# A two-layer language-model tower on one core: importance steps moved between the embeddings, and one batch's routing moved beside the second attention

### Which function is being tuned?

```
h = emb_weight[ids] + 2 * (lora_A[:, ids].T @ lora_B.T)          # 16 ranks, 256 columns
xn = layernorm(h)
importance = relu(xn @ wi1.T + bi1) @ wi2.T + bi2                  # one number per token
keep the 307 tokens of each batch with the largest importance as keys and values
h = h + sparse_attention(xn);  h = h + moe_8_experts(layernorm(h))
h = h + causal_latent_attention(layernorm(h))                      # 16 heads, 1024 tokens
x = layernorm(h); g = sigmoid(x @ expert_sel.T); top 4 of 32 experts per token
out = h + sum over the 4 of g * (relu(x @ keys[e]) @ values[e])
```

### Which lines change?

1. Embedding: the low-rank columns of a quad's four tiles are copied side by side and turned by one transpose (four before); its four products read 32 rows each at four row offsets, against four stacked copies of `lora_B`.
2. Importance: products and rows of batch 0 run between the embeddings, those of batch 1 right behind quad 3; before, all four came after the whole embedding. In the ranking, two comparisons of a tile (its own block, and all behind it) become one.
3. Second attention: the projection and routing of batch 0 are woven in from unit 4, one step every five entries, and its 32 scatters behind them, one every three entries, in GpSimd's stream. Before, the steps lay in the last unit and the scatters behind the attention.
4. Ending: behind the attention comes batch 1's projection, then the 64 pairs as steps of the ring of all eight PSUM banks, with the routing of batch 1 one step at a time between the first pair steps. Two of eight loads of the experts' weights start before the attention is left, and the copies wait for their part alone.

```diff
+def expert_steps(q):
+    out = [("qt", q + 2)] if q + 2 < len(PAIRS) else []
+    if 0 <= q + 1 < len(PAIRS):
+        out.append(("qu", q + 1))
+    return out + ([("qd", q)] if q >= 0 else [])
+
+def ending():
+    out, rest, done = [("left",)] + project_steps(1), route_steps(1), 0
+    for q in range(-2, len(PAIRS)):
+        for s in expert_steps(q):
+            out += [s] + rest[:1]
+            rest = rest[1:]
+        behind = q - GFIRST[1] - 9
+        if behind >= 0 and behind % 3 == 0 and done < GROUPS[0][1]:
+            out.append(("qc", done))
+            done += 1
+    return out + [("qc", t) for t in range(done, NT)]
...
-        seq1 = weave(seq1, seq1.index(("scores", NU - 1, 0, 0)), 1, project_steps(0) + route_steps(0))
+        seq1 = weave(seq1, seq1.index(("scores", NU // 2, 2, 0)), 5, project_steps(0) + route_steps(0))
+        seq1 = weave(seq1, seq1.index(("xeid", 0)) + 1, 3, [("xsc", 0, t, k) for t in range(8) for k in range(TOP1)])
...
-                 Steps(PLANS[1], [(RING, seq1), (WIDE, [("left",)] + project_steps(1)), ((0, 1), route_steps(1))])]
+                 Steps(PLANS[1], [(RING, seq1), (WIDE, ending())])]
...
 # SyncE
+            sp.wait_ge(vst_in[1], NU)
+            for i in range(8):
+                if i == 2:
+                    sp.wait_ge(dve_left, 5)
+                    sp.wait_ge(act_left, 5)
+                    for q in range(NXG):
+                        load_pair(q)
+                e = slice(i * E1 // 8, (i + 1) * E1 // 8)
+                sp.dma_start(wbig[:, e, :], e_w[:, e, :]).then_inc(wbig_in[i if i < 4 else 2 + i // 2], 16)
...
 # GpSimd, in the second attention's list of steps
+                    elif what == "xsc":
+                        scatter(*i)
...
 # VectorE, the ranking
-                    if t < 7:
-                        nc.vector.tensor_scalar(j[:, hi_:S], row[:, b, hi_:S], me, None, ALU.is_gt, ALU.add,
-                                                accum_out=rkp[:, t, 1:2])
...
-                    nc.vector.tensor_scalar(j[:, lo:hi_], row[:, b, lo:hi_], me, None, ALU.is_gt, ALU.add,
-                                            accum_out=rkp[:, t, 2:3])
+                    nc.vector.tensor_scalar(j[:, lo:S], row[:, b, lo:S], me, None, ALU.is_gt, ALU.add,
+                                            accum_out=rkp[:, t, 1:2])
...
 # ScalarE
+            def lora_columns(c):
+                act.wait_ge(table_in[c], 16 * TQ)
+                nc.scalar.activation(lora_rows[:, c * P:(c + 1) * P].rearrange("p (t r) -> p t r", t=TQ),
+                                     rows[:, c * TQ:(c + 1) * TQ, D + R - 32:D + R], ACT.Copy).then_inc(aT_sb, 1)
                 act.wait_ge(aT_mm, c + 1)
+                nc.scalar.activation(aT[:, c * P:(c + 1) * P], ps[:, 0, 0:P], ACT.Copy).then_inc(aT_sb, 1)
...
+            lora_columns(0)
+            lora_columns(1)
+            ln_scalar(0, 0)
+            lora_columns(2)
+            ln_scalar(0, 1)
+            lora_columns(3)
+            act.wait_ge(w_l0, 16 * 6)
+            hidden_importance(0)
+            hidden_importance(1)
+            ln_sd(0, 2)
+            importance_row(0)
+            importance_row(1)
+            ln_columns(0, 2)
+            ln_scalar(0, 3)
...
+            hidden_importance(2)
+            hidden_importance(3)
+            importance_row(2)
+            importance_row(3)
...
 # TensorE
+            def embed(c):
+                if c:
+                    pe.wait_ge(taken, c)
+                pe.wait_ge(aT_sb, 2 * c + 1)
+                pe.transpose(ps[:, 0, 0:P], lora_rows[:, c * P:(c + 1) * P], ident[:]).then_inc(aT_mm, 1)
+                pe.wait_ge(aT_sb, 2 * c + 2)
+                for t in range(TQ):
+                    mm = pe.matmul(ps[:, t, 0:D], aT[32 * t:32 * t + 32, c * P:(c + 1) * P],
+                                   loraB_sb[32 * t:32 * t + 32, :], start=True, stop=True)
+                mm.then_inc(prod, 1)
...
+            embed(0)
+            embed(1)
+            transposes(0, 0)
+            embed(2)
+            transposes(0, 1)
+            embed(3)
+            pe.wait_ge(w_l0, 16 * 6)
+            hidden(0)
+            hidden(1)
+            importance(0)
+            importance(1)
+            pe.wait_ge(hi_in, 2)
+            transposes(0, 2)
+            pe.wait_ge(imp_in, 2)
+            transposes(0, 3)
+            hidden(2)
+            hidden(3)
+            importance(2)
+            importance(3)
```

More of the change, by code:

```diff
@@ L440, in lm_tower @@
         vst_in = [sem(f"unit_values{l}") for l in range(2)]
-        wbig_in, xs_clear = sem("expert_weights_in"), sem("sorted_rows_cleared")
+        wbig_in, xs_clear = [sem(f"expert_weights_in{i}") for i in range(6)], sem("sorted_rows_cleared")
         hit_in, eidc_in, pos_in = ([sem(f"{n}{l}") for l in range(2)]
@@ L562, in attention_dma @@
                     mrow(v - 1)
-                    if layer == 1:
+                    if layer == 1 and v < 7:
                         clear_rows(v - 2)
+                    if layer == 1 and v == 6:
+                        clear_rows(5)
                 mrow(NU - 1)
@@ L636, in _ @@
             attention_dma(1)
[L639 to L643, removed]
             def load_pair(q):
@@ L649, in load_pair @@
                 if q >= NXG:
-                    sp.wait_ge(x_turned, q - NXG + 1)
+                    sp.wait_ge(mx_mm[1], STEPS[1].where[("qt", q - NXG)][0] + 1)
                 sp.dma_start(xg[:, q % NXG, :, :],
@@ L871, in gather @@
                           .then_inc(yg_in[t % NYG], 16)
[L873 to L876, removed]
+            for t in range(8):
+                for k in range(TOP1):
+                    scatter(1, t, k)
             bank, n = STEPS[1].bank_uses(("xot", 1, 1, KD - 1))
@@ L1134, in keep_values, with expert_weights, combine @@
                     dve.sem_inc(free[bank], 1)
+                def expert_weights(q):
+                    g, j = PAIRS[q]
+                    if j == 0:
+                        bank, n = steps.bank_uses(("xeid", g))
+                        dve.wait_ge(free[bank], n)
+                    if q >= NW:
+                        dve.wait_ge(mx_mm[1], steps.where[("qd", q - NW)][0] + 1)
+                    for i in range(6):
+                        if 4 * (i if i < 4 else 2 * i - 4) <= min(2 * j + 1, E1 - 1):
+                            dve.wait_ge(wbig_in[i], 16 if i < 4 else 32)
+                    for i in range(2):
+                        e = dve.value_load(eidi[0:1, g, 2 * j + i:2 * j + i + 1], min_val=0, max_val=E1 - 1)
+                        ins = nc.vector.tensor_copy(wbuf[:, q % NW, i, :].unsqueeze(1), wbig[:, ds(e, 1), :])
+                    ins.then_inc(w_in, 1)
+                def combine(t):
+                    dve.wait_ge(yg_in[t % NYG], 16 * TOP0 * B + 16 * TOP1 * (t // NYG + 1))
+                    for k in range(TOP1):
+                        ins = nc.vector.scalar_tensor_tensor(h[:, t, :], yg[:, t % NYG, k, :], rx8[:, t, k:k + 1],
+                                                             h[:, t, :], ALU.mult, ALU.add)
+                        if k < TOP1 - 1:
+                            link(ins)
+                    ins.then_inc(combined, 1)
                 nc.vector.memset(r_scan[:, :, 0:16], 0.0)
@@ L1169, in attention_dve @@
                         combine0(*i)
+                    elif what == "qt":
+                        expert_weights(*i)
+                    elif what == "qc":
+                        combine(*i)
                     elif what == "ystat":
@@ L1428, in piece_parts, with expert_columns, expert_relu, expert_result @@
                     act.sem_inc(free[bank], 1)
+                def expert_columns(q, k, bank):
+                    act.wait_ge(mx_mm[1], k + 1)
+                    nc.scalar.activation(xgT[:, q % 2, :, :, :].rearrange("p i k t -> p (i k t)"), ps[:, bank, :],
+                                         ACT.Copy).then_inc(free[bank], 1)
+                def expert_relu(q, k, bank):
+                    act.wait_ge(mx_mm[1], k + 1)
+                    nc.scalar.activation(hT[:, q % 2, :, :].rearrange("p i t -> p (i t)"), ps[:, bank, 0:2 * P],
+                                         ACT.Relu).then_inc(free[bank], 1)
+                def expert_result(q, k, bank):
+                    act.wait_ge(mx_mm[1], k + 1)
+                    if q >= NY:
+                        act.wait_ge(y_out[q % NY], 16 * (q // NY))
+                    nc.scalar.activation(yb[:, q % NY, :, :].rearrange("p i d -> p (i d)"), ps[:, bank, :], ACT.Copy)\
+                      .then_inc(y_in, 1)
+                    act.wait_ge(y_in, q + 1)
+                    act.sem_inc(free[bank], 1)
                 for what, *i, at in steps.all:
@@ L1432, in attention_act @@
                         probs(*i)
+                    elif what == "qt":
+                        expert_columns(*i, *at[:2])
+                    elif what == "qu":
```

(87 more changed lines are left out.)

126 lines of the change are left out of this document (15 added, 111 removed).

### What does the profiler show before the change?

One profiled execution on the slowest core, in us unless ns is written; L12 is line 12 of the kernel. 1 busy time (PEld: TensorE's weight loads), 2 busy tenths in 40 slices (PEclk: granted clock), 3 DMA queues, 4 the chain that ended last, 5 costly groups with the idle time before them and its releaser, 6 DMA issues.

```text
span 1025.7 us, 15931 instructions
## 1 busy us (share of the span) xinstructions
PE 834.1 (81%) x5260; PEld 493.6 (48%) x5260; DVE 655.2 (64%) x1645; ACT 505.6 (49%) x789; POOL 374.1 (36%) x437
## 2 busy tenths in 40 slices
PE   4757889999989876985779999999967399999800
PEld 2424433333556754642334444444543388988700
DVE  2487377777428577788788888888454633346523
ACT  1231236677653587343136666666654156665500
POOL 7681600000005546658112222222116674064165
PEclk9888969999979899998779999999989599999955
DMA  5112762532404244127665666885005799798553
GB/s 144 25 62 52 160 127 41 78 44 42 134 4 166 68 138 129 46 73 137 144 89 125 132 118 123 164 165 144 2 1 198 315 302 293 238 305 277 188 164 102
DMA packets 133104, 134.90 MB, mean 132 GB/s; under 512 B 13936, under 2 KB 116512, under 8 KB 131872
## 3 DMA queue, kind: packets, MB, share of 16 engines
q1 hardware_dynamic: 123920, 107.66, 41.7%
q0 software_dynamic: 9104, 26.23, 8.7%
HBM read 73.92 MB, written 65.82 MB: 136 GB/s over the span
## 4 chain that ended last, share of the span: by engine, by line
PE 61%; DVE 13%; POOL 9%; issue 6%; DMA 5%; ACT 4%; SPq 1%; DVEq 0%; POOLq 0%; ACTq 0%
PE ps L1637 11%; PE ps L1659 10%; PE ps L1620 8%; PE ps L1575 6%; PE ps L1586 5%; POOL sorted_x L787 3%; POOL oN L868 3%; PE ps L1562 3%; DMA ks<-k_parts 2%; PE ps L1760 2%; PE ps L1693 2%; PE ps L1750 2%; PE ps L1647 2%; POOL sorted_x L812 2%; DVE mA L928 1%
## 5 line engine op out<-in xcount | busy, mean ns | idle before, releaser
L1336 ACT ACTIVATE arena<-ps 128x1024 f32<-128x1024 f32 (+5 forms) x288 | 240.6, 881 | 157.5 <-PE ps L1620 156.2
L1659 PE MATMUL ps<-ks,arena 96*128 96x307 bf16 (+4 forms) x640 | 183.0, 335 | 26.8 <-DMA ks<-k_parts 18.6
L1620 PE MATMUL ps<-arena,ks 97*128 97x512 bf16 (+5 forms) x576 | 152.6, 349 | 3.0 <-DMA arena<-mT 2.4
L928 DVE TENSOR_REDUCE mA<-ps 128x1 f32<-128x512 f32 (+3 forms) x216 | 135.4, 665 | 28.8 <-PE ps L1664 19.6
L1637 PE MATMUL ps<-arena 128*32 128x512 f32 (+5 forms) x1152 | 135.4, 542 | 1.9 <-ACT arena L1336 0.6
L1659 PEld LDWEIGHTS ps<-ks,arena 96*128 96x128 bf16 x640 | 57.6, 99 | 152.2 <-issue 46.4
L928 DVE TENSOR_REDUCE mbf<-ps 128x1 bf16<-128x307 f32 x256 | 103.5, 472 | 19.9 <-PE ps L1659 19.2
L1266 DVE COPY tail<-wbig 128x512 f32 x128 | 55.6, 435 | 82.0 <-issue 48.2
L868 POOL DMA_INDIRECT oN<-sorted_y,wk_sb x64 | 61.8, 965 | 95.4 <-DMA sorted_y<-tail 66.1
L754 POOL TENSOR_TENSOR post<-eps 128x1 f32<-128x1 f32 x64 | 12.3, 193 | 195.1 <-ACT arena L1336 195.1
L1575 PE MATMUL ps<-tail 128*128 128x128 f32 x512 | 69.6, 279 | 8.2 <-issue 5.5
(11 more groups left out here) (225 smaller groups left out, 1420.6 us busy)
## 6 DMA issues: line engine op xcount, KB each, us to landing
ks<-sorted_x SPq DMA_DIRECT2D x64, 256.0 KB, 4.0
sorted_y<-tail SPq DMA_DIRECT2D x64, 256.0 KB, 3.1
sorted_x<-wk_sb SPq DMA_DIRECT2D x10, 1280.0 KB, 8.8
arena<-q_parts SPq DMA_DIRECT2D x96, 128.0 KB, 5.0
wbig<-in_e_w SPq DMA_DIRECT2D x8, 1024.0 KB, 16.2
q_parts<-arena SPq DMA_DIRECT2D x16, 384.0 KB, 2.5
ks<-k_parts SPq DMA_DIRECT2D x48, 128.0 KB, 7.3
sorted_x<-wk_sb SPq DMA_DIRECT2D x2, 1792.0 KB, 11.7
```

Source lines behind the costliest of these rows:

```text
L928: nc.vector.tensor_reduce(o, ps[:, bank, 0:per * w].rearrange("p (j k) -> p j k", j=per), AX.X, ALU.max).then_inc(free[bank], 1)
L1336: nc.scalar.activation(pT[0:n, g % 2, 2 * pair:2 * pair + 2, 0:w], ps[0:n, 2 * pair:2 * pair + 2, 0:w], ACT.Exp).then_inc(p_in[layer], 1)
L1620: mm = pe.matmul(ps[0:n, 2 * pair + j, 0:w], ks[0:QROWS + 1, a, hd, c * chunk:c * chunk + n], qs[0:QROWS + 1, a, hd, qh * QW + q0:qh * QW ...
L1659: mm = pe.matmul(ps[:, bank, j * w:(j + 1) * w], qs[0:QROWS, a, hd + j, qt * P:(qt + 1) * P], ks[0:QROWS, a, hd + j, k0:k0 + w], start=(j ...
```

### What were the times without the change?

| what | value |
|---|---|
| median of 3 runs | 1032.11 us |
| the profiled execution, own time | 1027.48 us |
| its span in the trace | 1025.7 us |
| TensorE busy | 834.1 us (81%) |
| VectorE busy | 655.2 us (64%) |
| ScalarE busy | 505.6 us (49%) |
| GpSimd busy | 374.1 us (36%) |
| mean granted TensorE clock | 0.906 |
| chain that ended last | PE 61%, DVE 13%, POOL 9%, issue 6%, DMA 5%, ACT 4% |

### What was expected?

VectorE was taken to bound the start, TensorE (VectorE nearly full) the second attention, and batch 1's routing to hold the ending's pairs; -13 + 3 - 6 = -16 us, from 1032 to 1016 us, between 1000 and 1030.

### Did it help?

Change in run time: +1.1%.

The kernel became slower: the median went from 1033.66 us (1031.95 to 1042.13, 4 runs of before beside it) to 1046.51 us (1040.37 to 1048.54, 4 runs). The ratio is 1.011, with a 95% interval of 1.0064 to 1.0156, so about 11 us of 1034. The two profiled executions differ by more (1027.48 us before, 1048.54 us after): the one lies at the low end of its runs and the other at the high end. Stages are therefore compared by their lengths, each from one profiled execution of a kernel.

What follows compares the result with a forecast made beforehand.

Steps and rivals of the forecast that it cites:

- −13 at the start: Start: batch 0's importance rows between the embeddings close the 12.7 us gap before the ranking almost entirely, about -13 us.
- +3 in the second attention: Second attention: woven routing and scatters load nearly full engines, value products wait for masks; end moves +3 us (-8 to +12).
- −6 at the ending: Ending: the first pair starts after batch 1's projection, some three pairs slip ahead of its rank product; about -6 us.
- takes that idle time away: Second attention: moving batch 0's steps into units 4 and 5 removes TensorE's 8 of 42 us idle in the last unit.
- the faster products help little: Start: faster row-group products gain little, as ScalarE's two importance steps precede quad 2's deviation and delay VectorE's normalization; no size given.
- The strongest way to the other side: Second attention: scatters hold units 6 and 7's masked blocks, routing stalls the maxima: 30 us instead of 3, 1043 us; slower 0.10.

### Why was the prediction wrong?

The forecast was 16 us faster (−13 at the start, +3 in the second attention, −6 at the ending), and the kernel came out about 11 us slower. The two gains did not come, and the loss was over four times its price.

**The main cause.** The kernel is about 11 us slower because units 4 to 7 of the second attention lengthen by 13.0 us (a unit is one batch and four heads, unit 7 the last): from 136.6 us to 149.6 us. The 136.6 us are of the changed kernel with batch 0's routing back in the last unit, its scatters behind the attention, the clears of their slots at their old place and batch 1's routing whole ahead of the pairs; it took 1035.15 us, ratio 1.0009. The units of the kernel before took 135.1 us, and 137.2 with the start alone changed, so the 13.0 are good to some 1.5 us. Of these, 8.8 us come from the 32 scatters in GpSimd's stream: with the scatters behind the attention and the routing still woven into units 4 and 5, they took 140.8 us. The other 4.2 us, good to some 2, come from the routing's place (140.8 against 136.6). The kernel's total time shows the whole (1.011 against 1.0009), but the share of the scatters is read from the units: the totals with and without them (1.011 and 1.007) have overlapping intervals.

**How the scatters cost it.** GpSimd works in program order, a scatter takes 1.3 us of it (0.97 to 1.03 and 0.30 until the next), and the masks of the diagonal stand behind scatters in the same stream. The first scatter waited for its slots until 736.01 us; three scatters then ran ahead of unit 6's first mask (739.76 us), and the value product came at 740.66 us. GpSimd was busy for 27.59 of unit 6's 35.93 us, against 7.17 of 31.72 without scatters. In the changed kernel's waits from 738 to 801 us (us in all, times, the longest; L1623 is the value product, L783 the mask):

```profile
PE ps L1623 <- POOL arena L783: 5.4, 6, 2.4
```

TensorE waited for six masks, 5.4 us in all, and the mean clock granted to it in unit 6 was 0.84 of full speed against 0.95 without the scatters.

**Why the routing's move gained nothing.** The prediction said that moving the steps into units 4 and 5 "takes that idle time away". It moved it. With the routing in the last unit, TensorE was idle for 11.2 of the 136.6 us of these units (busy 125.4); with the routing from unit 4 on, for 16.4 of 140.8 (busy 124.5). Unit 7 fell by 22.8 us, from 48.5 to 25.7, and units 4, 5 and 6 grew by 11.4, 12.4 and 3.2, together 27.0. These units had been full: TensorE busy for 29.58 of 29.81 us, VectorE for 24.9. In unit 5 VectorE is now busy for 36.21 of 42.23 us and TensorE for 35.80, so neither is full. That the attention's own steps wait at every exchange of a routing step between the two is argued from these busy times and not shown; the 5.2 us of more idle are measured.

**Step by step.**

1. The start, −13 us because the gap of 12.7 us ahead of the ranking closes and the gain "stays on the path": measured 0. With the changed start alone the kernel took 1033.87 us, ratio 0.9986 (0.9951 to 1.0021). Two things failed. First, the gap closed as forecast, to 0.3 us, but the last normalization itself ended 4.8 us later (47.14 us instead of 42.33), as 5.50 us of batch 0's importance products went ahead of quad 2's norm. The prediction had named this delay, ScalarE's two importance steps ahead of quad 2's deviation, as the reason why the faster products help little, and gave it no price in the sum. So the ranking began at 47.44 us, 7.6 us earlier. Second, and decisive, the ranking was taken to keep its length when moved; it took 48.1 us instead of 40.6 and ended at 95.57 us, before at 95.68. It had been moved beside GpSimd's bias addition and its work on batch 0's queries, and the first of its writes beside a fill. Batch 0's selection writes grew by 6.6 us (9.98 against 3.40), the diagonal reads of the two batches by 2.0 and 3.6 us (3.79 and 5.41 against 1.79 each); of these 12.2 us the rest of the ranking, with the merged comparison, gave back some 4.7. Taking two fills off GpSimd brought the ranking's end to 92.17 us, so 3.4 of the 7.6 us are shown to be theirs; that the rest is GpSimd's other work is read from the rows and was not tested by itself. That the ranking is on the path held: with its end 3.4 us earlier, TensorE's first product of the first attention came 2.7 us earlier.
2. The second attention, +3 us: the mechanism was named, GpSimd as the bound in units 6 and 7 with value products behind the masks, but the term was mis-sized: +13.0 us. The strongest way to the other side was this same one, with VectorE's routing steps stalling the row maxima, at 30 us. It happened at under half its price. That its 1043 us lies near the measured 1046.51 is luck: it still counted 19 us of gains at the start and the ending, which did not come.
3. The ending, −6 us because the first pairs start earlier and "the other pairs" stay: measured +2.2 us, no gain. The first pair did start 12.1 us earlier after the attention, at 25.6 instead of 37.7 us. But the stretch from the first pair to the last product, taken to stay, grew from 154.2 to 168.7 us. TensorE stood 5.5 us at batch 1's rank product, ahead of which three pairs' turns slipped in, as forecast, while VectorE worked on the routing and copied experts' weights in between (830.4 to 835.9 us); from gates to first scatter this routing took 25.2 us where batch 0's had taken 18.3 before. The waits ahead of the pairs' first products rose from 8.2 to 12.6 us, and TensorE was busy 4.5 us longer. In the changed kernel and its five variants, with and without the routing among the ring's pair steps, the ending took 243.0 to 246.9 us, against 243.1 before and 242.5 with the changed start alone; the waits ahead of the first products were 9.1 to 12.6 us there, and 9.0 with the changed start alone. What the ring by itself costs, 4 us at the most by these numbers, was not isolated; it stays open.

The four 32-row products of the first quad did become faster, 1.28 us instead of 3.77; that they would help little had been forecast.

### What carries over to other kernels?

Before work is moved into a stage, read that stage's rows: idle time in one unit is no gain when the work goes into units where TensorE is busy for 29.58 of 29.81 us. An engine that serves the critical engine in program order, like GpSimd with its masks, takes no long series of slow instructions ahead of them without a price, even when it looks idle for three quarters of the time: here 32 scatters of 1.3 us cost 8.8 us. And a stretch that starts earlier keeps its length only if what then runs beside it doesn't hold it: look at what the other engines do in the window into which it moves.

### What did the runs show of the hardware?

**VectorE held by GpSimd.** One VectorE operation of 128x307 that writes f32 from f32 was held for 2.45 us until a GpSimd fill of 10.33 us ended, though the fill writes a single partition (1x12288). A diagonal read, which has two inputs (128x128 each), took 1.23 us instead of 0.28 beside a GpSimd operation of 1.29 us, and another 2.29 us beside a bias addition; beside a fill, which reads nothing, seven such reads took 0.28 us each (from 49.66 us on). The comparisons of the ranking, which write an accumulator, kept their times: the longest of one kind took 1.07 us beside the fill of 10.33 us and again, in batch 1, without it.

The Trainium skill, page "SBUF — State Buffer", section "Who interferes with whom", states that VectorE and GpSimd share a pair of ports, and that whoever issues first holds it for the whole instruction while the other is blocked. It counts copies, casts and tensor_scalar without an accumulator among the VectorE operations that can take the pair. Of a VectorE operation with two inputs in SBUF it states that it contends with a GpSimd instruction that reads SBUF, and not with one that only writes it. The trace agrees in each: the writes without an accumulator were held by the fill, the two-input reads by the additions and not by the fill, and the comparisons not.

**Clears ahead of loads in one queue.** Four clears of DRAM took 14.58 us to issue where two took 4.38, and the six loads behind them 10.35 us instead of 4.23. With the routing in the last unit this held TensorE for 7.7 us and made unit 5 39.9 us instead of 29.8; beside the routing woven into units 4 and 5 the same clears cost nothing (140.9 against 140.8 us): there TensorE waited 0.5 us for these loads.
